# Attention outputs moved a quad later, behind the scores of the next quad, with the gate and the squares taken crosswise over two banks

### What is the reference?

```python
x = x + attn(cond(x, L0_cond_weights, itok_B_0_15), qkv_w, out_w, gate_w, norm_w)
x = x + ffn(cond2(x, W_gate, W_up, W_down, A_*, B_*, itok_B_2_6))

def attn(hidden, ...):                     # 32 heads of 128, blocks of 32 tokens: one block a sequence here
    qkv = silu(hidden @ qkv_w.T)           # q, k, v of each head
    scores = einsum('bhnd,bhmd->bhnm', q, k) * diag_decay
    out_h = einsum('bhnm,bhmd->bhnd', scores, v)
    xf = out over all heads, 4096 wide
    xf = xf * rsqrt(mean(xf * xf, -1) + 1e-5)
    gate = sigmoid(hidden @ gate_w.T)
    return gate * (norm_w * xf) @ out_w.T

def cond2(x, ...):                         # low-rank additions by sequence
    act = silu(gate(x)) * up(x)
    return down(act)

def ffn(x): return x @ (alpha * sign(W)).T + bias
```

### Which lines change?

The outputs of a quad stand directly behind the scores of the next quad, and the two pairs of a quad are projected behind the outputs of the next one (the last quad's outputs stand between the projections of pairs 10 and 11). Four gates are kept instead of two. VectorE takes the gate of the first output bank while ScalarE squares the second, then they swap. The high and low gate parts of a pair are made when the projection of the pair two before it has ended. The fold of the squares stands behind pair 12, the root and the load of the Silu table at step N. GpSimd's side loads are tied to the same points by new numbers (not shown).

```diff
@@ -66,23 +66,26 @@
 
 
 def attention_steps():
-    steps, last = [], PAIRS - 1
+    steps = []
     for q in range(QUADS):
         heads = range(4 * q, 4 * q + 4)
-        scores, outputs = [("S", h) for h in heads], [("O", h) for h in heads]
-        if q != 1:
-            steps += [("V", q, 0), ("V", q, 1)]
-        steps += [("Q", h) for h in heads] + [("G", 2 * q), ("G", 2 * q + 1)] + scores
         if q == 0:
-            steps += [("V", 1, 0), ("V", 1, 1)] + outputs
-        elif q < QUADS - 1:
-            steps += projected(2 * q - 2) + projected(2 * q - 1) + outputs
-        else:
-            steps += projected(2 * q - 2)[:2] + outputs + projected(2 * q - 2)[2:] + projected(2 * q - 1)
-
-
-    return steps + [("W", last - 1, 0, 0), ("W", last - 1, 1, 0), ("N",), ("W", last - 1, 0, 1), ("W", last, 0, 0),
-                    ("W", last, 1, 0), ("W", last - 1, 1, 1), ("W", last, 0, 1), ("W", last, 1, 1)]
+            steps += [("V", 0, 0), ("V", 0, 1)]
+        steps += [("Q", h) for h in heads] + [("G", 2 * q), ("G", 2 * q + 1)] + [("S", h) for h in heads]
+        if q:
+            steps += [("O", h - 4) for h in heads]
+        if q == QUADS - 1:
+            steps += projected(2 * q - 4) + [("O", h) for h in heads] + projected(2 * q - 3)
+            return steps + projected(2 * q - 2) + projected(2 * q - 1) + end_of_attention()
+        if q >= 2:
+            steps += projected(2 * q - 4) + projected(2 * q - 3)
+        steps += [("V", q + 1, 0), ("V", q + 1, 1)]
+
+
+def end_of_attention():
+    last = PAIRS - 1
+    return [("W", last - 1, 0, 0), ("W", last - 1, 1, 0), ("N",), ("W", last - 1, 0, 1), ("W", last, 0, 0),
+            ("W", last, 1, 0), ("W", last - 1, 1, 1), ("W", last, 0, 1), ("W", last, 1, 1)]
 
 
 def ffn_steps():
@@ -204,7 +207,7 @@
         t_hi, t_lo = sb("t_hi", [P, KH, TOK], F32R, att), sb("t_lo", [P, KH, TOK], F32R, att)
         vt = sb("vt", [P, 2, TILES, 4 * D], F32, att)
         qk = sb("qk", [P, 4, 2, TOK], F32, att)
-        tg = sb("tg", [P, 2, 2 * TOK], F32, att)
+        tg = sb("tg", [P, 4, 2 * TOK], F32, att)
         sm = sb("sm", [P, 4, TILES, HALF], F32, att)
         sq = sb("sq", [P, 2, 2 * TOK], F32, att)
         t1 = sb("t1", [P, 2, 2 * TOK], F32, att)
@@ -354,22 +357,22 @@
             for p in range(PAIRS):
 
                 pool.wait_ge(squared, p + 1)
+                g = 1 - p % 2
                 if p < 2:
-                    pool.tensor_copy(sq_acc[:, p, :], sq[:, p, :]).then_inc(sq_added, 1)
+                    pool.tensor_copy(sq_acc[:, g, :], sq[:, g, :]).then_inc(sq_added, 1)
                 else:
                     pool.wait_ge(sq_added, p - 1)
-                    pool.tensor_tensor(sq_acc[:, p % 2, :], sq_acc[:, p % 2, :], sq[:, p % 2, :], ALU.add
-                                       ).then_inc(sq_added, 1)
-                if p == 3:
+                    pool.tensor_tensor(sq_acc[:, g, :], sq_acc[:, g, :], sq[:, g, :], ALU.add).then_inc(sq_added, 1)
+                if p == 1:
...
@@ -469,6 +472,7 @@
                     pe.wait_ge(formed, PROJ["V", q, TILES - 1] + 1)
                 if h % 4 == 0 and q:
                     pe.wait_ge(gated, 2 * q)
+                    pe.wait_ge(squared, 2 * q)
                 for t in range(TILES):
                     for d in range(2):
                         for g in range(2):
@@ -694,22 +698,26 @@
                     dst = qk[:, h % 4, :, :].rearrange("p j n -> p (j n)")
                 else:
                     p = step[1]
-                    if p >= 2:
-                        act.wait_ge(gated, p // 2 * 2)
-                    dst, func, scale = tg[:, p % 2, :], ACT.Tanh, 0.5
+                    if p >= 4:
+                        act.wait_ge(gated, p // 2 * 2 - 2)
+                    dst, func, scale = tg[:, p % 4, :], ACT.Tanh, 0.5
                 act.activation(dst, src, func, scale=scale).then_inc(formed, 1)
 
-            def squares_and_gate_hi(q):
-                act.wait_ge(o_done, 4 * q + 4)
-                for g in range(2):
+            def squares(q):
+                for g in (1, 0):
+                    if g:
+                        act.wait_ge(o_done, 4 * q + 4)
+                    else:
+                        act.wait_ge(gated, 2 * q + 1)
                     if q:
-                        act.wait_ge(sq_added, 2 * q - 1 + g)
+                        act.wait_ge(sq_added, 2 * q - g)
                     act.activation(sq[:, g, :], bank_o[g][:, :], ACT.Square).then_inc(squared, 1)
-                act.wait_ge(gated, 2 * q + 2)
-                for pair in (2 * q, 2 * q + 1):
-                    if q:
-                        act.wait_ge(out_done, 2 * (pair - 1))
-                    act.activation(go_hi[:, pair % 2, :], t1[:, pair % 2, :], ACT.Copy).then_inc(goh_done, 1)
+
+            def gate_hi(pair):
+                act.wait_ge(gated, pair // 2 * 2 + 2)
+                if pair >= 2:
+                    act.wait_ge(out_done, 2 * (pair - 1))
+                act.activation(go_hi[:, pair % 2, :], t1[:, pair % 2, :], ACT.Copy).then_inc(goh_done, 1)
 
             def side_work(task):
                 if task[0] in ("abs", "sign"):
@@ -744,16 +752,24 @@
                     form(step)
                 if step == ("G", PAIRS - 1):
                     act.activation(warm[:, :], warm[:, :], ACT.Sqrt)
-                if step[0] == "O" and step[1] % 4 == 3:
-                    squares_and_gate_hi(step[1] // 4)
-
-            act.wait_ge(ss_done, 1)
-            act.activation(rstd[:, :], bank_ss[:, 0:TOK], ACT.Sqrt, scale=4.0 / HD, bias=eps[:, :]
-                           ).then_inc(rms_done, 1)
+                if step[0] == "O" and step[1] % 4 == 3 and step[1] < HEADS - 1:
+                    squares(step[1] // 4)
+                    if step[1] == 3:
+                        gate_hi(0)
+                        gate_hi(1)
+                if step[0] == "W" and step[1] < PAIRS - 2 and step[2] and step[3]:
+                    gate_hi(step[1] + 2)
+                if step == ("W", PAIRS - 5, 1, 1):
+                    squares(QUADS - 1)
+                if step[0] == "N":
+                    act.wait_ge(ss_done, 1)
+                    act.activation(rstd[:, :], bank_ss[:, 0:TOK], ACT.Sqrt, scale=4.0 / HD, bias=eps[:, :]
+                                   ).then_inc(rms_done, 1)
+                    act.activation(warm[:, :], warm[:, :], ACT.Silu)
+
             for k in range(KH):
                 act.wait_ge(x1_done, k + 1)
                 act.activation(hx_hi[:, k, :], x1[:, k, :], ACT.Copy).then_inc(hx_hi_done, 1)
-            act.activation(warm[:, :], warm[:, :], ACT.Silu)
 
             def activate(f):
                 act.wait_ge(gu_done, f + 1)
@@ -824,17 +840,22 @@
 
             def gate(q):
                 dve.wait_ge(formed, PROJ["G", 2 * q + 1] + 1)
+                dve.wait_ge(o_done, 4 * q + 4)
+                if q:
+                    dve.wait_ge(gol_done, 2 * q)
                 for g in range(2):
-                    dve.wait_ge(squared, 2 * q + g + 1)
+                    if g:
+                        dve.wait_ge(squared, 2 * q + 1)
                     dve.scalar_tensor_tensor(
                         out=t1[:, :, :].rearrange("p i (n g m) -> p g (i n) m", g=2, m=HALF)[:, g],
-                        in0=tg[:, :, :].rearrange("p i (n g m) -> p g (i n) m", g=2, m=HALF)[:, g], scalar=1.0,
+                        in0=tg[:, 2 * (q % 2):2 * (q % 2) + 2, :].rearrange("p i (n g m) -> p g (i n) m", g=2, m=HALF)[:, g], scalar=1.0,
                         in1=bank_o[g][:, :].rearrange("p (n m) -> p n m", m=HALF), op0=ALU.add, op1=ALU.mult
                         ).then_inc(gated, 1)
-                for pair in (2 * q, 2 * q + 1):
-                    dve.wait_ge(goh_done, pair + 1)
-                    dve.tensor_tensor(go_lo[:, pair % 2, :], t1[:, pair % 2, :], go_hi[:, pair % 2, :].bitcast(F32),
-                                      ALU.subtract).then_inc(gol_done, 1)
+
+            def gate_lo(pair):
+                dve.wait_ge(goh_done, pair + 1)
+                dve.tensor_tensor(go_lo[:, pair % 2, :], t1[:, pair % 2, :], go_hi[:, pair % 2, :].bitcast(F32),
+                                  ALU.subtract).then_inc(gol_done, 1)
 
             def side_work(task):
                 if task in SPLITS:
@@ -881,18 +902,26 @@
                     side_work(SIDE_AT[step])
                 if step[0] == "S":
                     mask(step[1])
-                if step[0] == "O" and step[1] % 4 == 3:
+                if step[0] == "O" and step[1] % 4 == 3 and step[1] < HEADS - 1:
                     gate(step[1] // 4)
-                if step == ("O", HEADS - 1):
+                    if step[1] == 3:
+                        gate_lo(0)
+                        gate_lo(1)
+                if step[0] == "W" and step[1] < PAIRS - 2 and step[2] and step[3]:
+                    gate_lo(step[1] + 2)
```

(14 more changed lines are left out.)

### What does the profiler show before the change?

How to read it: one execution, slowest core, us unless ns; L and a number is a source line. 1 busy time by engine, 2 the same in 40 slices (tenths; PEclk the granted TensorE clock), 3 DMA queues, 4 the chain that set the end, 5 groups by cost and what they waited for, 6 DMA issues and landing times.

```text
span 330.4 us, 8650 instructions; the slowest of 8 cores (329.4 to 330.4 us)
## 1 busy us (share of the span) xinstructions
PE 320.5 (97%) x3363; PEld 306.7 (93%) x3363; DVE 181.0 (55%) x251; ACT 182.3 (55%) x280; POOL 31.0 (9%) x32
## 2 busy tenths in 40 slices
PE   6799999999999999999999999999998999999996
PEld 5599899989998999999899989999998999999996
DVE  2546646944546754646354564447447746554434
ACT  1647569556538852764487375537574355665221
POOL 0001010058103001200300030002003000000000
PEclk9999999999999999999999999999999999999999
DMA  6996996647873647575445648571441015453001
GB/s 162 321 328 215 295 299 245 215 170 194 284 278 116 246 154 256 176 224 200 185 145 173 224 162 266 215 251 27 173 128 66 1 34 171 180 192 95 2 1 65
DMA packets 10648, 58.94 MB, mean 178 GB/s; under 512 B 1520, under 2 KB 3184, under 8 KB 5104
## 3 DMA queue, kind: packets, MB, share of 16 engines
q1 hardware_dynamic: 9504, 53.08, 48.0%
q0 software_dynamic: 816, 5.05, 4.9%
q10 hardware_dynamic: 288, 0.26, 0.2%
HBM read 57.86 MB, written 0.52 MB: 177 GB/s over the span
## 4 chain that ended last, share of the span: by engine, by line
PE 90%; DVE 3%; DMA 2%; ACT 2%; issue 2%; SPq 0%; DVEq 0%; ACTq 0%
PE bank L305 29%; PE bank L306 28%; PE bank L307 28%; PE bank L476 3%; DMA side_raw<-x_w_dram 2%; PE bank L461 2%; DVE w_lo L800 1%; ACT w_hi L670 1%; PE bank L596 1%; DVE res L957 1%; ACT L756 0%; ACT t_hi L736 0%; PE bank L394 0%; DVE w_lo L872 0%; DVE hx_lo L912 0%
## 5 line engine op out<-in xcount | busy, mean ns | idle before, releaser
L800 DVE TENSOR_TENSOR w_lo<-side_raw,w_hi 128x1024 fp32r<-128x1024 f32 (+1 forms) x85 | 95.9, 1152 | 44.6 <-ACT w_hi L670 44.3
L305 PE MATMUL bank<-t_hi,w_hi 128*128 128x256 f32 x384 | 108.0, 281 | 0.0
L306 PE MATMUL bank<-t_lo,w_hi 128*128 128x256 f32 x384 | 107.8, 281 | 0.0
L307 PE MATMUL bank<-t_hi,w_lo 128*128 128x256 f32 x384 | 107.8, 281 | 0.0
L670 ACT ACTIVATE w_hi<-side_raw 128x1024 fp32r<-128x1024 f32 (+1 forms) x85 | 82.1, 993 | 3.6 <-DMA side_raw<-ffn_w_dram 2.3
L305 PEld LDWEIGHTS bank<-t_hi,w_hi 128*128 128x128 f32 x384 | 72.3, 188 | 0.4
L306 PEld LDWEIGHTS bank<-t_lo,w_hi 128*128 128x128 f32 x384 | 72.4, 188 | 0.3
L307 PEld LDWEIGHTS bank<-t_hi,w_lo 128*128 128x128 f32 x384 | 72.3, 188 | 0.0
L305 PE MATMUL bank<-go_hi,w_hi 128*128 128x256 f32 x128 | 36.8, 288 | 0.1
L306 PE MATMUL bank<-go_lo,w_hi 128*128 128x256 f32 x128 | 36.0, 281 | 0.0
L307 PE MATMUL bank<-go_hi,w_lo 128*128 128x256 f32 x128 | 35.9, 281 | 0.0
(11 more groups left out here) (137 smaller groups left out, 496.3 us busy)
## 6 DMA issues: line engine op xcount, KB each, us to landing
side_raw<-weights_dram SPq DMA_DIRECT2D x39, 1024.0 KB, 6.1
side_raw<-ffn_w_dram SPq DMA_DIRECT2D x11, 768.0 KB, 4.9
side_raw<-x_w_dram SPq DMA_DIRECT2D x1, 1024.0 KB, 7.7
mask_sb<-masks_dram SPq DMA_DIRECT2D x8, 128.0 KB, 9.5
side_raw<-lin_n_dram POOLq DMA_DIRECT2D x1, 1024.0 KB, 6.3
side_raw<-lin_t_dram POOLq DMA_DIRECT2D x1, 1024.0 KB, 6.2
side_raw<-weights_dram SPq DMA_DIRECT2D x1, 512.0 KB, 8.7
xt<-x_t_dram SPq DMA_DIRECT2D x1, 512.0 KB, 8.4
```

What stands on the lines that cost most here:

```text
L305: pe.matmul(dst, l_h, r_h, start=first, stop=False, skip_group_check=shared)
L306: pe.matmul(dst, l_h, r_l, start=False, stop=False, skip_group_check=shared)
L307: return pe.matmul(dst, l_l, r_h, start=False, stop=last, skip_group_check=shared)
L800: dve.tensor_tensor(lo, src, hi.bitcast(F32), ALU.subtract).then_inc(lo_done, 1)
```

### How fast was the old version?

| what | value |
|---|---|
| time, median of 3 (lowest to highest) | 333.12 us (332.16 to 333.24) |
| profiled execution: its own time, its span | 331.99 us, 330.4 us |
| granted TensorE clock, all cores | 1.0 |
| PE busy | 320.5 us, 97% of the span |
| DVE busy, ACT busy, POOL busy | 181.0 us, 182.3 us, 31.0 us |
| chain that ended last: PE share | 90% |
| in that chain: outputs (L476), scores (L461) | 3%, 2% |
| one low part of a weight unit, 128x1024 (L800) | mean 1152 ns |
| one high part of it (L670) | mean 993 ns |
| one square of an output bank (L707), one gate (L829) | mean 596 ns, 684 ns |

### Faster or slower?

The edit cost 1.1% of the run time.

The changed kernel takes 336.94 us (335.77 to 337.23) against 333.18 us before; the ratio is 1.0106, 95% interval 1.0081 to 1.0132. So it is slower by about 1%, where 330.7 us was forecast.

What follows compares the result with a forecast made beforehand. TensorE was taken to bound the kernel, so only its losses between matmuls could be won: 1.2 (fewer blocks) + 0.8 (folded squares) + 0.4 (rk_lo) = 2.4 us from 333.12 us, predicting 330.7 us, range 329.4 to 332.5.

Steps and rivals of the forecast that it cites:

- Elsewhere nothing should move: Outside the three losses: output masks long done, projection inputs a quad old, banks with a whole quad to be read, except at the end.
- The step from scores to outputs is itself free: Attention: condition for winning 7 x 0.17 = 1.2 us when seven groups of outputs stand directly behind scores.
- each entry and exit of a block of small matmuls: Scores or outputs in attention: about 0.17 us a block; sixteen blocks become nine, saving 1.2 us.
- The wait of 1.3 us for the folded squares: Sum of squares behind the last outputs: five output projections let the fold finish in time; net gain 0.8 us.
- such a stall: Last pair's projection may stall, VectorE having a weight unit's low part (1.15 us) queued ahead; 0.5 us taken back.
- the wait of 0.4 us for rk_lo: Hangs on the 1.28 us Silu table load; moved to where TensorE still has projections, the wait goes, 0.4 us won.
- The way to "slower" that the prediction named: Late weight splits behind ScalarE's and VectorE's ordered waits, or last two pairs stalling a microsecond each: 334.3 us; slower 0.06.

### Why was the prediction wrong?

**The main cause: TensorE ran out of instructions.** With scores and outputs back to back, 256 TensorE instructions go through in 1.7 to 3.2 us where the stops fell; before the change no 256 between two such counts took less than 5.0 us. At fixed counts in its program, a multiple of 256 apart, TensorE then stood still for up to 1.88 us with no semaphore to wait for; at the longest stop a 16.4 KB instruction packet landed 1.5 us before it went on. On the slowest core the granted clock then fell from 1.0 to 0.5 for 3.4 us. Its stops of 1.88 and 0.54 us and about 1.5 us for the clock make 3.9 us of the 5.6 us by which that core's span grew. With the outputs parted from the scores by two gate projections, and all else of the change kept, one such stop of 0.33 us was left on one core and the kernel took 332.25 us, 0.9991 (0.9957 to 1.0025) of the time before, against 1.0106 (1.0081 to 1.0132) for the change. With the joined blocks kept and 96 harmless instructions put in front, the stops moved to other places, at the same count, and the ratio was 1.0026 (1.0002 to 1.0051): about 0.8% went with where the boundaries fell.

The packets confirm it. In the six traces, eight cores each, TensorE passes from one 256 to the next 1296 times, and its next matmul never started less than 0.95 us behind the landing of the packet. In 64 passages the packet landed less than 1.2 us before the last of the 256 in front started, or later; all 52 stops of 0.12 us or more at these counts are among them. Before the change the packets began up to 5.5 us behind the first of the 256, as late as in the change (up to 5.3 us), but the closest landed 1.4 us before it was needed. So nothing shows that the change slowed the packets; it took away the time in which they came.

The Trainium skill, "Runtime: NRT & Kernel Launch", section "Instruction fetch mechanics", says that instructions come in blocks of 16 KiB, 256 of them, that the next block is fetched while the current one runs, and that crossing a boundary is mostly hidden. The trace agrees on the size (0.46 MB in 28 packets) and, before the change, on the hiding: no stop of 0.12 us or more at such a place on any core. The same section of the Trainium skill gives TensorE a store of 128 KiB, 2048 instructions. If such a store were kept full, a joined block could not empty it; here TensorE ran dry at the end of one block of 256, so the measurement decides: no more than the next block was at hand.

**"Elsewhere nothing should move" was the step that failed.** The prediction looked at masks, gates, banks and buffers, found each wait long fulfilled up to the end of the attention, and was right in that. It took TensorE's own instructions as free. Before the change each group of small matmuls had projections on both sides, so that in seven of eight quads 256 instructions took about 6.7 us or more, in the last one 5.0 us between two of the counts, and no row of the profile before showed a stop at such a place.

**"The step from scores to outputs is itself free" failed too.** The prediction counted 0.17 us for each entry and exit of a block of small matmuls, saved seven times, 1.2 us. The exits were saved, but a step of 0.17 to 0.30 us stood in each of six quads between scores and outputs. It came from three waits that had long been fulfilled: moved ahead of the scores, they left no gap. From scores to scores a quad took about 30.57 us before and 30.60 to 30.64 us after on an undisturbed core, where no stop fell into it, so this term was worth nothing. With the waits moved it was 30.34 to 30.40 us, about 0.2 us less than before: the price of a block was right, and the free step was not.

**The end was mis-sized.** The wait of 1.3 us for the folded squares went, as forecast, but the projection of the last pair but one waited 1.0 us for its low gate part, where 0.5 us was allowed for such a stall: VectorE made a weight unit's low part (1.53 us) right ahead of it. These are its rows on core 4; TensorE went on at 254.80 us:

```profile
252.27 1.53 DVE L816 TENSOR_TENSOR w_lo<-side_raw,w_hi 128x1024 fp32r<-128x1024 f32 x1 [1.20 <-ACT w_hi L674]
253.72 0.68 DVE L857 TENSOR_TENSOR go_lo<-t,go_hi 128x512 fp32r<-128x512 f32 x1
```

The term was worth 0.3 us and not 0.8 us.

**What was right:** the wait of 0.4 us for rk_lo at the start of the FFN vanished, as the Silu table was loaded at 257.5 us on an undisturbed core, under the last projections.

**The way to "slower" that the prediction named was not the one.** It was to be ScalarE and VectorE waiting in their own order, or stalls of a microsecond for each of the last two pairs. One of the two did stall for 1.0 us, in place of the 1.3 us that were won. The kernel with outputs and scores apart has that order and that stall (0.8 us) too, and its 332.25 us show no loss from them.

What stays open: why the instruction packet began 1.2 us behind the start of the scores on some cores and 2.7 us behind on others at the same place; what lowered the clock in executions without a profile; and what made stops of 0.4 to 0.8 us at 75 to 77 us on some cores in the change and in all its variants. These don't lie at multiples of 256. They begin 0.5 to 1.0 us behind the last of GpSimd's eight indirect side loads, as does the one of 0.15 us on one core before the change; that the loads cause them is not shown.

### What carries over to other kernels?

Two groups of very short matmuls that stand apart may be hiding each other's instruction traffic: count the instructions per microsecond before joining them, and if 256 of them go through in a few microseconds, leave long matmuls between. In this case 5 us was enough in one kernel, and 6.8 us was not always enough in another. An idle engine with "issue" as the reason, at places a fixed number of instructions apart, is likely without instructions: when the instruction packets land, and a count moved by a few dozen instructions, show whether it is. A wait that is long fulfilled was hidden behind long matmuls and cost 0.2 to 0.3 us with two others behind short ones; it can be asked earlier.

### What did the runs show of the hardware?

- TensorE stood without instructions for up to 2.90 us after 256 of them had gone by in 3.9 us, with 2.3 us of projection among them; at the same instruction three other cores of that run had no stop.
- One 16.4 KB packet came for each 256 TensorE instructions. It took 0.9 to 2.4 us, began up to 8.1 us behind the first of the 256 in front, and the first of its matmuls started 0.95 us or more behind its landing (0.95 to 1.6 us at a stop).
- Behind stops of 1.83, 1.88, 2.08 and 2.90 us the granted clock was 0.5 for 3.4 us; behind one of 1.61 us on another core it stayed at 1.0.
- Three fulfilled waits between two groups of short matmuls made a gap of 0.16 to 0.33 us; ahead of the groups, behind long matmuls, they made none (0.21 us from the last long matmul to the scores with them and without).
